# Down weights loaded two groups behind, weight parts split further ahead, and GpSimd's share put beside the gatings, in an attention and expert kernel

### What is the reference?

```python
# layer 0: 16 experts of 176 units, top 4, and a shared expert of 704; layer 1: 32 experts of 96 units, top 8
x = x + xattn_0(layernorm(x), ctx)
g = einsum('nh,ehi->eni', h, w_gate)          # h = layernorm(x)
u = einsum('nh,ehi->eni', h, w_up)
y = einsum('eni,eih->enh', silu(g) * u, w_down)
x = x + einsum('enh,ne->nh', y, comb)         # layer 0 also + sigmoid(h @ sh_gate_w) * shared(h)
x = x + readout_1(layernorm(x), ctx)          # softmax(h @ ctx.T) @ ctx
x = x + experts_1(layernorm(x))
```

### What does the change do?

Down weights are loaded two groups later in the order of loads (from the seventh on). Group 8's down product is split as well, so its down weights get a high part (ScalarE) and a low part (VectorE), and its turned units a low part (VectorE). The points at which ScalarE and VectorE make parts are set by tables (HIGH_TO, LOW_TO and others) that go further ahead: up to group 10 before the second attention, all by group 8 of the second layer. GpSimd, which took its pieces as soon as their high parts were there, first waits for the silu and up product of a given earlier group.

```diff
--- before.py
+++ after.py
@@ -81,17 +81,23 @@
 
 EARLY_GROUPS = 2
 EARLY_HIGH = {0: 0.5, 6: 0.75, 9: 1, 11: 1.25, 13: 1.5}
-AHEAD_SILU = 4
-LEAD = 4
-BETWEEN = 3
+DOWN_BEHIND = 2
 HIGH_BY = lambda j, p: "V" if j == EARLY_GROUPS else "A"
 LOW_BY = lambda j, p: "P" if j < EARLY_GROUPS or p == PIECES - 1 else "V"
 
 
-SPLIT_DOWN = (5, 6, 9, 10, 11, 12)
+SPLIT_DOWN = (5, 6, 8, 9, 10, 11, 12)
 DOWN_HIGH_AT = {2: (5,), 3: (6,), 7: (9,), 8: (10,), 9: (11,), 10: (12,)}
-DOWN_LOW_AT = {3: (5, 6), 7: (9,), 8: (10,), 9: (11,), 10: (12,)}
-PREPARED_AT, BETWEEN_SPLIT = 2, (2.5, 2.75)
+DOWN_LOW_BEFORE = {4: (6,), 7: (8,), 8: (9,)}
+DOWN_LOW_AT = {3: (5,), 9: (10,), 10: (11, 12)}
+HIGH_TO = {0: (4.5, 5), 1: (5.5, 6), 2: (7.25, 7.5), 3: (8.25, 8.5), 4: (9.25, 9.75), 5: (10.25, 10.25), 6: (10.75, 10.75),
+           7: (12.5, 13)}
+LOW_TO = {0: (4.5, 5), 1: (5.5, 6), 2: (7.25, 7.5), 3: (8.25, 8.75), 4: (9.25, 9.75), 5: (10.25, 10.25),
+          7: (11.5, 12.25), 8: (12.25, 13)}
+HIGH_FIRST, BETWEEN_LOW, BETWEEN_HIGH = {0: 4, 7: 12}, (10.5, 11.25), (11, 11.25, 11.5)
+DOWN_FIRST = {7: (8,)}
+PREPARED_AT = 2
+LOW_BESIDE = {4: 2, 5: 3, 6: 4, 7: 5, 8: 6, 10: 7, 11: 9, 12: 10}
 DOWN_SLOTS, DOWN_PIECES = 3, 2
 
 
@@ -374,17 +380,31 @@
             sp.wait_ge(mask_cleared, 1)
             sp.dma_start(mask_in[0:1, :], a["mask_row"]).then_inc(LD["mask_row"], 16)
             sp.dma_start(late[:, :], a["late"]).then_inc(LD["late"], 16)
-            for j in range(GROUPS):
+
+            def load_gate_up(j):
+
                 for b in range(SPLIT_BLOCKS):
                     if j >= RING:
                         sp.wait_ge(F["gu"[b]], j - RING + 1)
                     sp.dma_start(raw[:, j % RING, b, :], a["weights"][j, :, b, :]).then_inc(ld_w[j % RING][b], 16)
+
+            def load_down(j):
+
                 if j >= DOWN_RING:
                     sp.wait_ge(F["down"], j - DOWN_RING + 1)
                 sp.dma_start(w_down[:, j % DOWN_RING, :], a["weights"][j, :, SPLIT_BLOCKS, :]).then_inc(ld_down[j % DOWN_RING], 16)
+
+            for j in range(GROUPS):
+                load_gate_up(j)
+                if j < DOWN_RING:
+                    load_down(j)
+                elif j >= DOWN_RING + DOWN_BEHIND:
+                    load_down(j - DOWN_BEHIND)
                 if j == 1:
                     sp.dma_start(gather[:, :, :], a["gather"]).then_inc(LD["gather"], 16)
                     sp.dma_start(mask_u8[:, :], a["mask_u8"].partition_broadcast(P)).then_inc(LD["mask_u8"], 16)
+            for j in range(GROUPS - DOWN_BEHIND, GROUPS):
+                load_down(j)
             sp.wait_ge(R[1]["x_added"], 1)
             sp.dma_start(out, x[:, :]).then_inc(st_out, 16)
             sp.wait_ge(st_out, 16)
@@ -436,7 +456,13 @@
             pool.wait_ge(LD["late"], 16)
             pool.tensor_scalar(centre[:, 0, :], ident, float(D), -1.0, ALU.mult, ALU.add).then_inc(A["centre"], 1)
             pool.memset(centre[:, 1, :], -1.0).then_inc(A["centre"], 1)
-            low.until(GROUPS)
+            for j in range(GROUPS):
+                if j in LOW_BESIDE:
+                    pool.wait_ge(F["silu"], LOW_BESIDE[j] + 1)
+                    pool.wait_ge(F["u"], LOW_BESIDE[j] + 1)
+                elif j >= G0:
+                    pool.wait_ge(B["pT_copied"], 1)
+                low.until(j + 1)
 
         N_CONSTS = 2 * KT + 1
 
@@ -558,13 +584,16 @@
             def experts(first, last):
                 silu(first)
                 silu(first + 1)
-                high.until(first + AHEAD_SILU)
+                high.until(HIGH_FIRST[first])
+                for n in DOWN_FIRST.get(first, ()):
+                    down_high(n)
                 for j in range(first, last + 1):
                     units_out(j)
+                    before, behind = HIGH_TO.get(j, (0, 0))
+                    high.until(before)
                     if j + 2 <= last:
-                        high.until(j + LEAD + 0.5)
                         silu(j + 2)
-                        high.until(j + LEAD + 1)
+                    high.until(behind)
                     for n in DOWN_HIGH_AT.get(j, ()):
                         down_high(n)
 
@@ -574,20 +603,20 @@
             act.preload_act_table(ACT.Silu)
             experts(0, G0 - 1)
 
-            high.until(G0 + BETWEEN_SPLIT[0])
             act.preload_act_table_set("natural_log_exp_and_others")
             for k in range(KT):
                 act.wait_ge(N[2]["turned"], k + 1)
                 act.activation(hT[:, k, :], ps_turn[k], ACT.Copy).then_inc(B["hT"], 1)
             root(2)
-            high.until(G0 + BETWEEN_SPLIT[1])
+            high.until(BETWEEN_HIGH[0])
             act.wait_ge(B["top"], 1)
             act.activation(att[:, :], ps[4][:, 0:P], ACT.Exp, bias=rcol[:, 0:1], scale=rstd[:, 2:3],
                            accum_out=rcol[:, 1:2]).then_inc(B["exp"], 1)
             act.wait_ge(B["pT"], 1)
             act.activation(attT[:, :], ps[5][:, 0:P], ACT.Copy).then_inc(B["pT_copied"], 1)
-            high.until(G0 + BETWEEN)
+            high.until(BETWEEN_HIGH[1])
             features(B["hT_built"], R[1])
+            high.until(BETWEEN_HIGH[2])
             root(3)
             router(1, R[1])
             act.preload_act_table(ACT.Silu)
@@ -775,18 +804,23 @@
                 gated(first)
                 gated(first + 1)
                 for j in range(first, last - 1):
-                    low.until(j + LEAD + 0.5)
+                    before, behind = LOW_TO.get(j, (0, 0))
+                    low.until(before)
+                    if j == first and j in SPLIT_DOWN:
+                        unit_low(j)
+                    for n in DOWN_LOW_BEFORE.get(j, ()):
+                        down_low(n)
                     gated(j + 2)
                     if j + 1 in SPLIT_DOWN:
                         unit_low(j + 1)
-                    low.until(j + LEAD + 1)
+                    low.until(behind)
                     for n in DOWN_LOW_AT.get(j, ()):
                         down_low(n)
                     if j == PREPARED_AT:
                         for_second_layer()
                 if last in SPLIT_DOWN:
                     unit_low(last)
-                low.until(last + 1 + BETWEEN_SPLIT[0])
+                low.until(LOW_TO.get(last - 1, (0, 0))[1])
                 dve.wait_ge(F["down"], last + 1)
 
 
@@ -806,6 +840,7 @@
 
             dve.wait_ge(B["x_added"], 2)
             moments(2, x)
+            low.until(BETWEEN_LOW[0])
             dve.wait_ge(B["scores"], 1)
             link(dve.tensor_reduce(rcol[:, 2:3], ps[4][:, 0:P], AX, ALU.max, negate=True))
 
@@ -816,7 +851,7 @@
             link(dve.tensor_scalar(weight[:, 0:1], rcol[:, 1:2], LEAST_WEIGHT, None, ALU.max))
             dve.tensor_scalar(weigh[:, :], ident, weight[:, 0:1], None, ALU.mult).then_inc(B["scaled"], 1)
             link(dve.reciprocal(weight[:, 1:2], weight[:, 0:1]))
-            low.until(G0 + BETWEEN_SPLIT[1])
+            low.until(BETWEEN_LOW[1])
 
             features(B["hT_built"], R[1])
             low_features(R[1])
```

### Where does the old version spend its time?

One profiled execution on the slowest core, in us unless ns is written; L12 is line 12 of the kernel. 1 busy time (PEld: TensorE's weight loads), 2 busy tenths in 40 slices (PEclk: granted clock), 3 DMA queues, 4 the chain that ended last, 5 costly groups with the idle time before them and its releaser, 6 DMA issues.

```text
span 103.8 us, 1831 instructions; the slowest of 8 cores (102.6 to 104.0 us)
## 1 busy us (share of the span) xinstructions
PE 98.5 (95%) x556; PEld 75.3 (73%) x556; DVE 84.4 (81%) x220; ACT 73.3 (71%) x147; POOL 46.8 (45%) x59
## 2 busy tenths in 40 slices
PE   6999999999989999999999999979999999999990
PEld 2355766665758868678888889837888888897980
DVE  6559989777975689999499998857779999995941
ACT  5569597979851599987697973874199999655410
POOL 7751989999229203974040405004000999600000
PEclk9999999999999999999999999999999999999999
DMA  1889997999999997059999999999991000000001
GB/s 42 188 190 295 313 327 232 322 338 256 254 313 300 336 339 300 21 164 243 265 260 309 276 341 333 300 300 335 333 339 49 6 0 0 0 0 3 0 0 51
DMA packets 6779, 21.47 MB, mean 207 GB/s; under 512 B 881, under 2 KB 1778, under 8 KB 6770
## 3 DMA queue, kind: packets, MB, share of 16 engines
q1 hardware_dynamic: 6626, 21.23, 66.7%
q10 hardware_dynamic: 144, 0.13, 0.4%
HBM read 21.23 MB, written 0.13 MB: 206 GB/s over the span
## 4 chain that ended last, share of the span: by engine, by line
PE 92%; DVE 3%; issue 1%; ACT 1%; DVEq 0%
PE ps L1039 35%; PE ps L1062 12%; PE ps L1079 8%; PE ps L1051 5%; PE ps L898 5%; PE ps L843 5%; PE ps L930 4%; PE ps L885 4%; PE ps L949 1%; PE ps L942 1%; PE ps L912 1%; PE ps L1104 1%; PE ps L951 1%; DVE k_bd L672 1%; PE ps L866 1%
## 5 line engine op out<-in xcount | busy, mean ns | idle before, releaser
L349 POOL TENSOR_TENSOR w_lo<-raw,w_hi 128x512 fp32r<-128x512 f32 x19 | 33.4, 1779 | 37.7 <-ACT w_hi L445 37.7
L445 ACT ACTIVATE w_hi<-raw 128x512 fp32r<-128x512 f32 x48 | 27.6, 628 | 0.0
L349 DVE TENSOR_TENSOR w_lo<-raw,w_hi 128x512 fp32r<-128x512 f32 x33 | 24.9, 794 | 0.1
L1039 PE MATMUL ps<-w_hi,hT_hi 128*128 128x512 f32 (+2 forms) x52 | 22.2, 426 | 0.0
L1039 PE MATMUL ps<-w_lo,hT_hi 128*128 128x512 f32 (+2 forms) x52 | 20.5, 393 | 0.0
L748 DVE SCALAR_TENSOR_TENSOR arena<-arena,rout,ps 128x96 f32<-128x96 f32 (+10 forms) x59 | 15.2, 324 | 2.9 <-ACT arena L542 2.7
L1039 PE MATMUL ps<-w_hi,hT_lo 128*128 128x512 f32 (+2 forms) x52 | 16.2, 393 | 0.0
L1062 PE MATMUL ps<-w_down,unitT 128*128 128x256 f32 (+1 forms) x56 | 13.4, 381 | 0.0
L542 ACT ACTIVATE arena<-ps,rstd 128x512 f32<-128x512 f32 (+1 forms) x13 | 8.7, 685 | 6.2 <-PE ps L1039 6.2
L626 DVE TENSOR_REDUCE neg_max<-ps 128x2 fp32r<-128x512 f32 x16 | 10.6, 689 | 2.2 <-PE ps L885 2.1
L1039 PEld LDWEIGHTS ps<-w_hi,hT_hi 128*128 128x128 f32 x52 | 9.8, 188 | 2.8 <-issue 0.6
(11 more groups left out here) (166 smaller groups left out, 149.8 us busy)
## 6 DMA issues: line engine op xcount, KB each, us to landing
raw<-in_weights SPq DMA_DIRECT2D x26, 512.0 KB, 8.6
w_down<-in_weights SPq DMA_DIRECT2D x13, 512.0 KB, 9.3
late<-in_late SPq DMA_DIRECT2D x1, 224.0 KB, 5.3
proj<-in_proj ACTq DMA_DIRECT2D x1, 131.0 KB, 3.1
x<-in_x SPq DMA_DIRECT2D x1, 128.0 KB, 2.9
mem<-in_mem SPq DMA_DIRECT2D x1, 128.0 KB, 3.1
out_x<-x SPq DMA_DIRECT2D x1, 128.0 KB, 1.8
gather<-in_gather SPq DMA_DIRECT2D x1, 72.0 KB, 10.9
```

Source lines behind the costliest of these rows:

```text
L349: eng.tensor_tensor(piece("lo", j, p), piece("raw", j, p), piece("hi", j, p).bitcast(F32), ALU.subtract).then_inc(lo_done[who], 1)
L445: high = Splitter(act, "A", lambda o, i: act.activation(o, i, ACT.Copy))
L1039: m = pe.matmul(o, rows_part[:, k, :], weights_part[:, slot, b, k * UNITS:k * UNITS + n], start=(i == 0), stop=(i == len(steps) - 1))
```

### What were the times without the change?

| | |
|---|---|
| median of three runs | 106.57 us (105.9 to 106.78) |
| the profiled execution: its time, its span | 106.97 us, 104.0 us |
| PE busy | 98.5 us, 95% of the span |
| DVE, ACT, POOL busy | 84.4, 73.3, 46.8 us |
| DMA | 21.47 MB, mean 207 GB/s |
| ScalarE's high parts (L445), mean of 48 | 628 ns |
| VectorE's low parts (L349), mean of 33 | 794 ns |
| GpSimd's low parts (L349), mean of 19 | 1779 ns |
| chain that ended last | PE 92%, DVE 3%, issue 1%, ACT 1% |

### What was expected?

TensorE was taken to set the pace from 40 us on: 106.57 - 0.31 (group 8's split) + 0.1 (between the layers) = 106.4 us, less 0.2 us of small waits: 106.2 us, range 105.5 to 106.8 us.

### Faster or slower?

Slower: a run takes 1.5% more time than it did.

The changed kernel took 107.59 us (median of six runs, 107.47 to 107.87), the kernel before 105.85 us in six runs (105.52 to 106.78): a ratio of 1.015, 95% interval 1.0114 to 1.0187. It is slower by 1.7 us, outside the range that was forecast.

A forecast was written before the change was run, and what follows sets the result against it.

The forecast's parts named there:

- TensorE sets the pace, so only its own work can show; splitting group 8's down product saves 0.31 us: From 40 us on, TensorE's pieces follow without a gap; group 8's down product falls from 1.73 to 1.42 us.
- Between the layers the added low parts fit in VectorE's waits, 0.1 us lost: Between the layers, VectorE's two added low parts fit in its waits nearly whole, losing 0.1 us at most.
- VectorE gets its 2 us back, and no new stall exceeds 0.1 us: VectorE's about 2 us of added work is paid back by parts done before 72 us and GpSimd; stalls at most 0.1 us.
- The strongest way to slower is that VectorE does not get its time back, 107.8 us: At 80 to 90 us, TensorE waits for group 9's gating and group 8's low parts, 1.5 us; over 1% slower: chance 0.08.
- GpSimd beside the gatings comes near 1.28 us, VectorE's 0.62 us shortens too: GpSimd's subtraction, 4.12 us beside VectorE's five, nears its 1.28 us alone beside PSUM-reading gatings; VectorE's 0.62 us should shorten.
- The transfers end 2 to 3 us earlier and give nothing directly: Later down weight loads find slots free; transfers end 2 to 3 us earlier, without direct gain as no TensorE piece waited.
- Small waits near 42 to 44 us may go, 0.2 us: TensorE's small waits near 42 to 44 us may go with the relief of the loads, 0.2 us more saved.

### Why the prediction missed

The prediction was 106.2 us, hardly faster, in a range of 105.5 to 106.8; measured was 107.59 us against 105.85, a ratio of 1.015 (1.0114 to 1.0187). The main cause of the slowdown is two new stalls of TensorE behind VectorE, waits of 0.6 and 1.1 us. Both come from where work was put. Putting right one place or the other gives back 0.8 us each. With both put right the kernel took 106.05 us where the kernel before took 106.46 on the same chip, a ratio of the means of 1.0002 (0.9955 to 1.0048), with the split of group 8 kept. The numbers of a stretch below are those from VectorE's first addition of layer 0's result to its last addition: 34.07 us before, 35.95 us in the changed kernel.

- "TensorE sets the pace, so only its own work can show; splitting group 8's down product saves 0.31 us": the saving is right. With group 8 alone made plain again the stretch grew by 0.29 us (35.95 to 36.24 us). That only TensorE's own work can show holds only as long as nothing makes it wait, and two things did.
- "Between the layers the added low parts fit in VectorE's waits, 0.1 us lost": this step failed, 0.82 us was lost. The time of the parts was right (1.40 us for two, once nothing ran beside them); what was left out is that the change releases GpSimd's part of group 9 in that very place. The two VectorE parts took 2.38 us. With GpSimd's part moved behind the low parts of the second layer's rows and nothing else altered, the stretch fell by 0.82 us and the kernel to 1.0071 (1.0028 to 1.0113) of the one before. With one VectorE part fewer and GpSimd left alone it fell by 0.84 us.
- The records show what such a collision costs. GpSimd's part takes 1.28 us alone. In the kernel before, where it began while VectorE was in a run of five parts, the five took 3.10 us, 0.62 each, and it took 4.12 us itself. Between the layers of the changed kernel GpSimd got in, and VectorE's second part has a record of 1.68 us instead of 0.69. Instructions that read one operand from PSUM were not held: the six gatings of a group took 1.37 to 1.38 us with GpSimd beside them and 1.36 to 1.37 without, the cast 0.29 and 0.28. The Trainium skill, "SBUF — State Buffer", section "Who interferes with whom", says that a VectorE instruction with two inputs in SBUF and a GpSimd instruction that reads SBUF exclude each other, the one that issues first holding the ports for its whole length. By that rule the trace agrees between the layers: 0.69 + about 1.0 us held is 1.7 us. In the run of five it does not agree in so simple a form: GpSimd's part began 0.14 us after the first of the five and stayed out for the four that began after it.
- "VectorE gets its 2 us back, and no new stall exceeds 0.1 us": half right, and the half that failed cost the most. VectorE had time again: it was idle for 1.4 us from 80 to 88 us, where it had been full, and the gating of group 12 began 4.30 us behind the start of group 9's down product, before 4.31. But the tables also moved the low parts of group 11's down weights behind that gating, and the split product of group 11 waited 1.1 us for them. The prediction summed VectorE's load and did not follow which product needs which part. With those parts one step earlier the 1.1 us wait became one of 0.3 us and the stretch fell by 0.83 us; that run's own time, 107.77 us and 1.0138 (1.0072 to 1.0205), does not settle it. With GpSimd's part moved as well the stretch fell by 1.63 us, the sum of the two, and the time went from 1.0071 to 1.0002, though their intervals overlap.
- "The strongest way to slower is that VectorE does not get its time back, 107.8 us": near in size by luck, and wrong in kind for the changed kernel. With 2 us of VectorE's work taken out the 1.1 us wait stayed as it was, with VectorE idle for 1.47 us just ahead of group 12's gating.
- "GpSimd beside the gatings comes near 1.28 us, VectorE's 0.62 us shortens too": the first is right where it was beside gatings (1.30 and 1.27 us for groups 10 and 11; group 12's fell among low parts, 1.44 us). The second was misread from the rows: 0.62 us is already the unheld pace, as two such parts take 1.28 us with GpSimd at rest, so there was nothing to shorten. VectorE's mean was 794 ns before and 796 after, and 766 once GpSimd's part between the layers was moved. Without GpSimd's waits in layer 0, though, that layer's end came 1.07 us later.
- "The transfers end 2 to 3 us earlier and give nothing directly": they ended about 7 us earlier, and TensorE waited for none of them from 40 us on, before or after.
- "Small waits near 42 to 44 us may go, 0.2 us": they did not; the chain has the same 1.92 and 2.99 us there, before 1.92 and 2.98.

The sum over the stretch closes. With GpSimd's part moved it is 35.13 us, which is 1.06 us over the kernel before although group 8 saves 0.29: so the tail costs 1.35 us, and as the gating of group 12 was in time there, that is the order's. Then 0.82 (collision) + 1.35 (order) - 0.29 (group 8) = 1.88 us. Of the 1.35 us, putting the low parts back one step earlier returns 0.83. The other 0.5 us stays, now as a late gating of group 12, behind an unbroken run of VectorE. In that run a third meeting with GpSimd lengthened group 9's two low parts from 1.28 to 2.38 us, and with group 8 plain this meeting did not take place (1.29 us). Whether the meeting or group 8's added work itself makes that rest is open.

### What carries over to other kernels?

When work that is off the critical path is moved, list for each product of the busiest engine the last helper instruction it needs, and check that this one still comes in time: an engine with idle time can be late, because its queue runs in order. For two engines that exclude each other, the release of one must be placed by what the other does for the next two microseconds. A stretch between two fixed instructions, read on several cores, settles 0.3 us where whole times with intervals of one per cent do not.

### What did the runs show of the hardware?

- A blocked instruction shows as busy, not as waiting: the held VectorE part stands in the chain with 1.68 us, and the view of waits puts nothing down to GpSimd. The sign is the length, against 0.69 us for the same shape.
- Which of the two is held does not follow from one simple sign in these rows. A run of five VectorE parts kept GpSimd out to its end (4.12 us). Between the layers, where VectorE's rows have a pause of 0.04 us, GpSimd got in. In the tail of the changed kernel it got in as well, at 87.34 us, where VectorE's rows have no pause (two parts from 86.35 us for 1.28 us, the held one from 87.55 us).
- Also an instruction of VectorE with one SBUF tensor was held: the scaling of the identity (128x128) took 0.67 us with GpSimd beside it and 0.29 us else. The same section of the Trainium skill's "SBUF — State Buffer" says that such instructions contend where they run in a mode that takes both port pairs.
